# Graph network, first layer's sums: batches in pairs, four buffers, runs of 28 chunks

**Profiler page.** One profiled execution on the slowest core, in us unless ns is written; L12 is line 12 of the kernel. 1 busy time (PEld: TensorE's weight loads), 2 busy tenths in 40 slices (PEclk: granted clock), 3 DMA queues, 4 the chain that ended last, 5 costly groups with the idle time before them and its releaser, 6 DMA issues. The chain is left out here.

```text
span 12205.4 us, 275547 instructions
## 1 busy us (share of the span) xinstructions
PE 7881.8 (65%) x88351; PEld 6885.0 (56%) x88351; DVE 6221.5 (51%) x21536; ACT 2610.5 (21%) x7285; POOL 6001.2 (49%) x5927
## 2 busy tenths in 40 slices
PE   5867999987999976222222236778762566566665
PEld 5857888876888863222222236667652555555553
DVE  8975666655666663111111155555555555555556
ACT  3541222222222222000000021111111333333333
POOL 1324444424444432666666605555542666666662
PEclk8879999999999988555555568999986656656665
DMA  1024544444554444111111133333322111111113
GB/s 35 0 58 108 120 121 119 118 114 113 120 122 119 119 120 184 45 46 45 46 45 45 46 88 89 84 83 85 84 62 71 42 42 42 42 42 41 42 42 62
DMA packets 826163, 930.60 MB, mean 76 GB/s; under 512 B 135365, under 2 KB 720557, under 8 KB 825709
## 3 DMA queue, kind: packets, MB, share of 16 engines
q1 hardware_dynamic: 640390, 537.10, 15.4%
q0 software_dynamic: 185216, 386.21, 13.9%
q10 hardware_dynamic: 487, 6.55, 0.2%
HBM read 801.28 MB, written 134.46 MB: 77 GB/s over the span
## 5 line engine op out<-in xcount | busy, mean ns | idle before, releaser
L475 POOL DMA_INDIRECT ring<-att_table,idx x1592 | 1682.8, 1057 | 998.0 <-ACT idx L462 457.0
L475 POOL DMA_INDIRECT ring<-rel_table,idx x1568 | 1484.3, 947 | 784.2 <-issue 463.7
L1168 PE MATMUL psum<-state,ring 128*128 128x128 bf16 x24420 | 1636.0, 221 | 186.4 <-issue 142.2
L542 PE MATMUL psum<-sel,ring 128*128 128x128 f32 x3136 | 649.2, 396 | 1639.0 <-DVE sel L511 970.5
L1168 PEld LDWEIGHTS psum<-state,ring 128*128 128x128 bf16 x24420 | 1407.6, 99 | 387.4 <-issue 282.1
L542 PEld LDWEIGHTS psum<-sel,ring 128*128 128x128 f32 x3136 | 614.6, 303 | 1674.1 <-DVE sel L511 992.6
L1122 DVE TENSOR_SCALAR state<-iota_row,state 128x128 f32<-128x128 f32 x5684 | 1542.3, 357 | 5.4 <-PE psum L1182 5.4
L1338 POOL DMA_INDIRECT state<-hyp_table,state x980 | 966.0, 986 | 736.9 <-DMA state<-hyp_table,state 393.2
L1101 POOL DMA_INDIRECT ring<-rows,idx x812 | 787.6, 970 | 900.6 <-ACT idx L1146 760.9
L1101 POOL DMA_INDIRECT ring<-gcn_table,idx x812 | 785.5, 967 | 893.1 <-ACT idx L1146 753.7
L1115 DVE TENSOR_SCALAR ring<-state,iota_col 128x640 bf16<-128x640 bf16 x1628 | 566.9, 390 | 1218.2 <-DMA state<-drow 864.2
(11 more groups left out here) (407 smaller groups left out, 14151.4 us busy)
## 6 DMA issues: line engine op xcount, KB each, us to landing
state<-xparts SPq DMA_DIRECT2D x814, 192.0 KB
state<-drow SPq DMA_DIRECT2D x814, 160.0 KB
rel_table<-tout SPq DMA_DIRECT2D x98, 512.0 KB, 2.6
ring<-xparts SPq DMA_DIRECT2D x199, 192.0 KB
ring<-srow SPq DMA_DIRECT2D x199, 192.0 KB
ring<-rows SPq DMA_DIRECT2D x70, 448.0 KB
ring<-att_table,idx POOLq DMA_INDIRECT x1592
ring<-rel_table,idx POOLq DMA_INDIRECT x1568
```

The costliest lines, as they stand in the source:

```text
L475: pool.indirect_dma_start(out=ring[:, u, k, 0:width], out_offset=None, in_=table, in_offset=bass.IndirectOffsetOnAxis(ap=idx[:, u, k:k + 1 ...
L542: last = nc.tensor.matmul(psum[:, u % 2, 0:WIN], ring[:, u, k, 0:D], sel[:, u % 2, k, :], start=(k == 0), stop=(k == K - 1))
L1168: last = nc.tensor.matmul(rowsP[v][:, j * P:(j + 1) * P], reach[v][:, t, j * P:(j + 1) * P], xwin[v][:, t, i, :], start=(t + i == 0), stop ...
```

**Starting point.**

| what | value |
|---|---|
| median of three runs | 12213.52 us (12204.4 to 12225.31) |
| profiled execution | 12207.62 us, its span 12205.4 us |
| TensorE matmuls / VectorE / GpSimd / ScalarE busy | 7881.8 / 6221.5 / 6001.2 / 2610.5 us |
| gather matmuls (L1168), both passes | 24420 recorded, 1636.0 us busy |
| scatter matmuls (L1182), both passes | 22736 recorded, 1130.5 + 517.0 us busy |
| indirect DMAs (L1101), both passes | 1624, 787.6 + 785.5 us |
| copies from PSUM (L1156), one a batch | 812, 704 ns each |

**Task.**

```python
def spmm(edge_row, edge_col, edge_val, m):
    gathered = edge_val[:, None] * m[edge_col]
    return jax.ops.segment_sum(gathered, edge_row, num_segments=N_NODES)
# in the first layer edge_row is src, edge_col is dst, edge_val is edge_weight
h = jax.nn.relu(spmm(edge_row, edge_col, edge_val, x @ W1))
out = spmm(edge_row, edge_col, edge_val, h @ W2)
```

**Patch.** A run has 28 chunks instead of 27, so there are 56 runs instead of 58. TensorE does two gathers and then two scatters, with the loop unrolled over four batches and the first four of each group taken out of it; the matmuls that clear the sums now follow that group's first two gathers. `picks`, `got`, `xwin`, `wanted` and `fetched` have four buffers. GpSimd issues a pair's four indirect DMAs only after both gathers of that pair. The lists of fetched rows (`fetch`) are laid out by pairs, and the loads are spread over four semaphores of each kind.

```diff
-GC = 27
+GC = 28
 HS = P // 2
-JQ = 2
-JP = SJ - JQ
+JQ = (2, 2)
+JP = (SJ - JQ[0], SJ - JQ[1])
+QA = (0, JQ[0])
+QP = JQ[0] + JQ[1]
 GB = -(-(-(-E // P)) // GC)
-assert GB % 2 == 0 and (GB + 1) * GC <= EC and AW * SW <= NPAD and AW <= P
+assert GB % 4 == 0 and (GB + 1) * GC <= EC and AW * SW <= NPAD and AW <= P
 CELLS = SG * GB * SJ
-CT = -(-(CELLS + SJ) // P)
+CT = -(-(CELLS + 2 * SJ) // P)
 BC = SJ * P
-PC = JP * P
+PC = (JP[0] * P, JP[1] * P)
...
-        picks = [in_state(SJ * P).rearrange("p (j d) -> p j d", d=P) for _ in range(2)]
-        got = [in_state(PC) for _ in range(2)]
-        xwin = [in_state(3 * D).bitcast(BF16).rearrange("p (t i f) -> p t i f", t=2, i=3) for _ in range(2)]
-        wanted = [in_state(PC // 2).bitcast(BF16) for _ in range(2)]
+        picks = [in_state(SJ * P).rearrange("p (j d) -> p j d", d=P) for _ in range(4)]
+        got = [in_state(PC[u % 2]) for u in range(4)]
         assert after[0] <= NPAD - FETCH
-        reach = [ring_flat[:, v * PC:(v + 1) * PC].bitcast(BF16).rearrange("p (t e) -> p t e", t=2)
-                 for v in range(2)]
-        zeros_b = ring_flat[:, 2 * PC:2 * PC + 256].bitcast(BF16)
-        fetched = [ring_flat[:, 2 * PC + 256 + v * JQ * D:2 * PC + 256 + (v + 1) * JQ * D
-                             ].rearrange("p (q f) -> p q f", f=D) for v in range(2)]
+        wanted = [sel_flat[:, u * (BC // 2):u * (BC // 2) + PC[u % 2] // 2].bitcast(BF16) for u in range(4)]
+
+        def in_ring(words):
+            at, ring_at[0] = ring_at[0], ring_at[0] + words
+            assert ring_at[0] <= RING * K * ROW5
+            return ring_flat[:, at:at + words]
+
+        ring_at = [0]
+        xwin = [in_ring(3 * D).bitcast(BF16).rearrange("p (t i f) -> p t i f", t=2, i=3) for _ in range(4)]
+        reach = [in_ring(PC[v]).bitcast(BF16).rearrange("p (t e) -> p t e", t=2) for v in range(2)]
+        zeros_b = in_ring(256).bitcast(BF16)
+        fetched = [in_ring(JQ[u % 2] * D).rearrange("p (q f) -> p q f", f=D) for u in range(4)]
...
-                    def load(n, b, v):
+                    def load(n, b, u):
                         at = sp.value_load(gbase_i[0:1, bass.ds(b, 1)], min_val=0, max_val=TOP)
                         sp.wait_ge(sem("gat"), n + 1)
-                        sp.dma_start(xwin[v].rearrange("p t i f -> p t (i f)"),
+                        sp.dma_start(xwin[u].rearrange("p t i f -> p t (i f)"),
                                      xparts[bass.ds(at, SW), :].rearrange("(t p) c -> p t c", p=P)
-                                     ).then_inc(sem(f"xin{v}"), 16)
+                                     ).then_inc(sem(f"xin{u}"), 16)
                         sp.wait_ge(sem("reach"), n + 1)
-                        sp.dma_start(wanted[v], drow[bass.ds(n * BC, PC)].partition_broadcast(P)
-                                     ).then_inc(sem(f"din{v}"), 16)
+                        sp.dma_start(wanted[u], drow[bass.ds(n * BC, PC[u % 2])].partition_broadcast(P)
+                                     ).then_inc(sem(f"din{u}"), 16)
...
-                            for v in range(2):
-                                pool.wait_ge(sem("staged"), sg * GB + it * 2 + (v + 1))
+                        with pool.Fori(0, IT) as it:
+                            for u in range(4):
+                                if u % 2 == 0:
+                                    pool.wait_ge(sem("gat"), sg * GB + it * 4 + (u + 6))
+                                    pool.sem_inc(sem("issued"), 1)
+                                pool.wait_ge(sem("staged"), sg * GB + it * 4 + (u + 1))
                                 pool.sem_inc(sem("issued"), 1)
-                                for q in range(JQ):
+                                for q in range(JQ[u % 2]):
                                     pool.indirect_dma_start(
-                                        out=fetched[v][:, q, :], out_offset=None, in_=table,
-                                        in_offset=bass.IndirectOffsetOnAxis(ap=idx[:, v, q:q + 1], axis=0)
-                                    ).then_inc(sem(f"g{v}"), 16)
-                    for v in range(2):
-                        pool.wait_ge(sem(f"g{v}"), LAST // 2 * 16 * JQ)
-                    pool.dma_reset(range(sem("g0").num, sem("g1").num + 1))
+                                        out=fetched[u][:, q, :], out_offset=None, in_=table,
+                                        in_offset=bass.IndirectOffsetOnAxis(ap=idx[:, u, q:q + 1], axis=0)
+                                    ).then_inc(sem(f"g{u}"), 16)
...
-                    def to_slots(n, v, loaded):
-                        dve.wait_ge(sem(f"din{v}"), loaded)
-                        dve.wait_ge(sem("gat"), n + 1)
+                    def to_slots(n, u, loaded):
+                        dve.wait_ge(sem(f"din{u}"), loaded)
+                        dve.wait_ge(sem("gat"), n + 3)
                         for t, at in ((0, iota_col), (1, iota_col2)):
-                            ins = nc.vector.tensor_scalar(reach[v][:, t, :], wanted[v], at[:, :], None,
+                            ins = nc.vector.tensor_scalar(reach[u % 2][:, t, :], wanted[u], at[:, :], None,
                                                           ALU.is_equal)
                         ins.then_inc(sem("reach"), 1)
...
-                        with dve.Fori(0, GB // 2) as it:
-                            for v in range(2):
-                                n = sg * GB + it * 2 + v
-                                to_slots(n + 1, 1 - v, sg * (GB * 8) + it * 16 + (16 + 16 * v))
-                                to_sources(n, v)
+                        with dve.Fori(0, IT) as it:
+                            for u in range(0, 4, 2):
+                                n = sg * GB + it * 4 + u
+                                for v in range(2):
+                                    to_slots(n + (v + 2), (u + v + 2) % 4,
+                                             sg * (IT * 16) + it * 16 + (16 + 16 * (u >= 2)))
+                                for v in range(2):
+                                    to_sources(n + v, u + v)
...
-                        with act.Fori(0, GB // 2) as it:
-                            for v in range(2):
-                                n = sg * GB + it * 2 + v
-                                act.wait_ge(sem("gat"), n + 3)
-                                act.wait_ge(sem("scat"), n + 1)
-                                nc.scalar.activation(got[v], rowsP[v], ACT.Copy).then_inc(sem("got"), 1)
-                                stage(n + 1, 1 - v)
+                        with act.Fori(0, IT) as it:
+                            for u in range(0, 4, 2):
+                                n = sg * GB + it * 4 + u
+                                for v in range(2):
+                                    act.wait_ge(sem("gat"), n + (v + 5))
+                                    act.wait_ge(sem("scat"), n + (v + 1))
+                                    nc.scalar.activation(got[u + v], rowsP[v], ACT.Copy
+                                                         ).then_inc(sem("got"), 1)
+                                for v in range(2):
+                                    stage(n + (v + 2), (u + v + 2) % 4,
+                                          sg * (GB // 2 * QP) + it * (2 * QP) + ((u // 2 + 1) * QP + QA[v]))
...
-                    def gather(n, v, loaded):
-                        pe.wait_ge(sem("reach"), n + 3)
-                        pe.wait_ge(sem(f"xin{v}"), loaded)
+                    def gather(n, u, loaded):
+                        v = u % 2
+                        pe.wait_ge(sem("reach"), n + 5)
+                        pe.wait_ge(sem(f"xin{u}"), loaded)
                         pe.wait_ge(sem("got"), n + 1)
-                        for j in range(JP):
+                        for j in range(JP[v]):
                             for t in range(2):
                                 for i in range(3):
                                     last = nc.tensor.matmul(rowsP[v][:, j * P:(j + 1) * P],
                                                             reach[v][:, t, j * P:(j + 1) * P],
-                                                            xwin[v][:, t, i, :],
+                                                            xwin[u][:, t, i, :],
                                                             start=(t + i == 0), stop=(t + i == 3))
                         last.then_inc(sem("gat"), 1)
...
-                    def scatter(n, v, fetches):
+                    def scatter(n, u, fetches):
                         pe.wait_ge(sem("got"), n + 3)
                         pe.wait_ge(sem("picked"), n + 1)
+                        own = JP[u % 2]
                         for j in range(SJ):
-                            if j == JP:
-                                pe.wait_ge(sem(f"g{v}"), fetches)
-                            rows = got[v][:, j * P:(j + 1) * P] if j < JP else fetched[v][:, j - JP, :]
```

(146 more changed lines are left out.)

**Forecast.** TensorE was taken to bound both first-layer sums, with stalls beside GpSimd's indirect DMAs. Gains of 111 + 25 + 169 = 305 us at best were cut to 255 us for the stall's open cause: 11958 us, range 11780 to 12095 us.

**After the run.** Slower: a run takes 7.9% more time than it did.

The changed kernel takes 13178.91 us (median of 8 runs, 13167.49 to 13205.49) where the kernel before, beside it on the same chip, takes 12214.23 us: a ratio of 1.0792, 95% interval 1.078 to 1.0804. It is 965 us slower; 11958 us was forecast.

The account below looks back on a forecast made before the run.

Parts of the forecast that it names:

- What bounds the stage: Both first-layer sums: TensorE sets the pace; 0.43 us of a 3.97 us batch is a stall put down to indirect DMAs.
- An instruction supply that falls behind by itself: TensorE's gathers: other possible cause of the 0.43 us stall a batch, said to look alike; no chance given.
- half of the stalls to go: Gathers of both sums: four DMAs moved mostly beside two scatters remove half of 784 stalls of 0.43 us, 169 us.
- group ends: At 14 group ends, two gathers ahead of the clearing matmuls hide their wait (22.5 us in about ten groups): some 25 us.
- The way to a slower time: Four DMAs in a row land late, each pair's scatter waits 0.5 us more, no stall removed: 12274 us; chance slower 0.05.
- Fewer batches: Both passes: runs of 28 chunks make 784 batches instead of 812, 28 x 3.97 = 111 us saved.

**Why the prediction was wrong.**

**The main cause.** The change puts four indirect DMAs of GpSimd in a row, 4.7 us from the first one's start to the last one's end. While GpSimd makes them, TensorE runs on for some 40 matmuls and then gets about one each 0.7 us, until about 1 us after the last. So the gathers of each pair begin with a trickle of some 3.3 us in which only a handful of matmuls pass, and when they go on, some run at the lower of TensorE's two clock levels. With the same code and a pause after every two of the four, the kernel took 0.982 of the time before instead of 1.079; without the indirect DMAs, 0.948. The four in a row thus cost 0.131 of the time before (1.079 - 0.948), some 1600 us of 12214.23; two and two cost 0.035, some 420 us, of which 38.0 us are waits for rows that land late.

**What bounds the stage: right in the main.** The prediction said that TensorE sets the pace of both sums and that 0.43 us of a 3.97 us batch were a stall caused by GpSimd's indirect DMAs. With those DMAs left out a pair took 6.78 us, 3.39 us a batch, and with plain DMAs of ScalarE's queue in their place, of the same size, the time was the same (0.948 of the time before). The 0.58 us between 3.97 and 3.39 are more than the 0.43; the pair order may have a part in them, as no run had the old order without the indirect DMAs. An instruction supply that falls behind by itself, the alternative that it named, would have stalled there too.

**The step that failed: "half of the stalls to go".** This term of the prediction took the stall for an overlap, as if a gather lost time only where an indirect DMA ran beside it, so that moving four of them to the two scatters would save half, 169 us. The trace before already spoke against this: the first 21 gathers of a batch ran at full pace beside the second DMA, and the stall came after it. What counts is how long GpSimd makes transfers without a pause, against the lead that TensorE has, that is how far it runs on before it stalls. Two in a row, 2.2 us from the first start to the second end, almost fit within it (a gap of 0.39 us a pair with one DMA a batch, and of 0.2 to 0.3 us in a batch before the change); four in a row do not. The term was not 169 us gained but, with the group ends, some 1100 us lost: the kernel before with runs of 28 chunks and nothing else stands at 0.986, the whole change at 1.079, and 0.093 of 12214.23 us is 1136 us.

**The clock was not in the sum.** The mean granted clock in the first sum fell from 0.99 to 0.89, and 56 gathers took 3.29 us in one pair and 6.03 us in another. Over both sums the gathers were busy for 2002.0 us, against 1406.7 us for the same number without indirect DMAs: 595 us more, beside the idle time that the trickle leaves. Part of it are the trickle's single matmuls, 0.22 us each in the rows, part gathers at the lower clock; how the 595 us divide stays open.

**The way to a slower time** that the prediction named was four in a row, but through rows that land late, priced at 0.5 us a pair. The rows were not late: no wait for them shows before the scatters of the changed kernel. The loss was in the gathers, and 1136 us over 392 pairs is 2.9 us a pair, almost six times as large.

**Fewer batches and group ends.** Runs of 28 chunks alone saved 166 us (151 to 191 by the interval) where 111 us were forecast; direction right, size too small, and the rest has not been explained. The group ends, 25 us of gain in the prediction, came out the other way. The clearing matmuls no longer wait (2.6 us instead of 32.8), but the two gathers now ahead of them do: 64.1 us at twelve group ends, and 37.9 us still with the indirect DMAs left out. VectorE makes the `reach` matrices of these gathers only after it has added up the finished sums, so the wait moved and grew.

**What to carry to other kernels.**

Count how long GpSimd makes indirect transfers without a pause, not only what they overlap: beside a TensorE that streams small matmuls, two in a row cost it a gap of 0.2 to 0.4 us, and four in a row cost more than all that the reordering could win. Gathering DMAs into one burst "out of the way" of another engine takes away the pauses in which that engine catches up. Where the rows allow a plain DMA, the queue of ScalarE moved as many bytes at no cost to TensorE (0.948 of the time before, as with no fetch at all). And matmuls placed ahead of a wait hide it only if their own inputs do not stand behind the same work: here they did.

**What the runs showed of the hardware.**

- GpSimd's indirect DMAs slow TensorE without a semaphore or a lack of bandwidth that the profile shows: it has only "issue" for it (866.1 us before the gathers of the changed kernel, none with the DMAs left out). The lead was counted as the matmuls between the first DMA's start and the first gap: about 39 before the change (18 of a scatter, 21 of a gather), about 40 after it, about 39 with one DMA a batch, about 50 where the four began as soon as their index tiles were ready and not after the pair's gathers. The stall ended 0.6 to 1.0 us after the last GpSimd row.
- A lead counted in matmuls looks like a queue that empties. The Trainium skill, "Advanced Engine Details and Errata", section "Engine Queue Depths", gives TensorE a queue depth of 64. The 40 to 50 matmuls are of that order, and with a weight load each they are 80 to 100 instructions, which is more; no run here shows that it is this queue, nor what it is in GpSimd's work that keeps it from being filled; both stay open.
- The clock follows: after a trickle the granted clock was at times at its lower level, 1.2 GHz (0.51 granted, 56 matmuls in 6.03 us, 108 ns each), at others at the upper, 2.4 GHz (1.00 granted, 3.29 us, 59 ns each). Without the indirect DMAs it stayed at 0.99 over the stretch from 1000 to 1500 us where the changed kernel had 0.89.
